# Graph message passing: eps added on GpSimd, one step's weighted sums on TensorE, and a new order on every engine

## The edit

The additions of eps (one in each step, one in the update, one in the output) go from ScalarE to GpSimd. The messages of the third step (slots 4 and 5) are no longer summed on VectorE: GpSimd makes diagonal matrices of their weights, two for each slot, and TensorE multiplies the messages by them into the PSUM region in which `agg` is transposed. The rich step's own part is multiplied once into `rich_ps` and copied three times into the bank by ScalarE, as the other steps' seeds are, in place of a product with a threefold moving operand. The lists of TensorE, ScalarE, VectorE and GpSimd are written anew, each as one sequence for a graph.

```diff
+SUMMED = 2
+        diag = sb("diag", [P, 2, 2, NH, P])
...
+        def rich_own(G):
+
+            pe = nc.tensor
+            pe.wait_ge(rankr_done, G.n)
+            pe.wait_ge(sel32_done, G.n)
+            pe.wait_ge(own_done, G.n)
+            for h in range(NH):
+                last = pe.matmul(rich_ps[:, 0, 0:O], sel32[:, G.par, h, :], own[:, G.par, h, :], start=(h == 0), stop=(h == NH - 1))
+            last.then_inc(own_r_psd, 1)
...
         def gather(G, T):
-            if T.levels is None:
-                wait(pe, gelu_done, T.s - T.bank_back + 1)
-                pe.wait_ge(sel32_done, G.n)
-                for h in range(NH):
-                    pe.matmul(pre[T.bank][:, 0:T.kn, :], sel32[:, G.par, h, :], own[:, G.par, h, :].unsqueeze(1).to_broadcast([P, T.kn, O]),
-                              start=(h == 0), stop=False, skip_group_check=True)
-            else:
-                pe.wait_ge(seed_done, (S - 1) * (G.n - 1) + T.bank + 1)
+            pe.wait_ge(seed_done, T.s + 1)
...
         def transpose_agg(G, a_end, ranks, fast=True):
                 nc.tensor.matmul(end_ps[:, 0, :, :], agg_r[:, :], sel_t[:, G.par], start=True, stop=False, skip_group_check=True)
+                nc.tensor.wait_ge(gelu_done, S * (G.n - 1) + SUMMED + 1)
+                nc.tensor.wait_ge(diag_done, 2 * G.n)
+                for a in range(2):
+                    for h in range(NH):
+                        nc.tensor.matmul(end_ps[:, 0, h, :], msg[:, SUMMED, a * NH + h, :], diag[:, G.par, a, h, :], start=False, stop=False,
+                                         skip_group_check=True)
...
         def seed(G, T):
+            if T.levels is None:
+                nc.scalar.wait_ge(own_r_psd, G.n)
+                nc.scalar.copy(pre[T.bank][:, 0:T.kn, :], rich_ps[:, 0, 0:O].unsqueeze(1).to_broadcast([P, T.kn, O])).then_inc(seed_done, 1)
...
         def square(T):
-            nc.scalar.wait_ge(ssq_done, T.s + 1)
-            kn = T.kn
-            nc.scalar.activation(var1[:, T.buf, 0:kn], ssq[:, T.buf, 0:kn], ACT.Identity, bias=eps_o[:, 0:1]).then_inc(var_done, 1)
...
         def rsqrt(T):
+            pool.wait_ge(ssq_done, T.s + 1)
+            pool.tensor_tensor(var1[:, T.buf, 0:kn], ssq[:, T.buf, 0:kn], eps_o[:, 0:kn], ALU.add).then_inc(var_done, 1)
             pool.wait_ge(var_done, T.s + 1)
             wait(pool, norm_done, T.s - T.back + 1)
             pool.tensor_tensor(rstd[:, T.buf, 0:kn], var1[:, T.buf, 0:kn], minus_half[:, 0:kn], ALU.pow).then_inc(rstd_done, 1)
...
+        def make_diagonal(G, a, at_dve):
+            pool = nc.gpsimd
+            wait(pool, *at_dve)
+            pool.wait_ge(wgt_done, G.n)
+            wait(pool, aggt_ps, G.n - 2)
+            k = LEVELS[SUMMED][a]
+            pool.tensor_tensor(diag[:, G.par, a], ident32[:, :].unsqueeze(1).to_broadcast([P, NH, P]),
+                               wgt[:, G.par, :, k:k + 1].to_broadcast([P, NH, P]), ALU.mult).then_inc(diag_done, 1)
...
         def pool_graph(g, c):
+            if there(g, c - 1):
+                make_diagonal(graph(g, c - 1), 1, dve_step(g, c, 0))
+            if there(g, c):
+                rsqrt(step(g, c, 0)[1])
+            if there(g, c):
+                rsqrt(step(g, c, 1)[1])
+            if there(g, c - 3):
+                rstd_out(graph(g, c - 3))
+            if there(g, c - 2):
+                rstd_update(graph(g, c - 2))
+            if there(g, c):
+                rsqrt(step(g, c, 2)[1])
+            if there(g, c - 2):
+                residual(graph(g, c - 2), 0, *dve_step(g, c, 2))
+            if there(g, c - 2):
+                residual(graph(g, c - 2), 1)
+            if there(g, c):
+                rsqrt(step(g, c, 3)[1])
+            if there(g, c - 2):
+                residual(graph(g, c - 2), 2, *dve_step(g, c, 3))
+            if there(g, c):
+                make_diagonal(graph(g, c), 0, dve_step(g, c, 3))
```

More of the change, by code:

```diff
@@ L283, in gnn_kernel @@
         acc_done = sem("acc_done")
+        diag_done = sem("diag_done")
         aggt_ps = sem("aggt_ps")
@@ L339, in store_y, with transpose_mask @@
             nc.sync.dma_start(out[G.b].rearrange("(h p) o -> p h o", p=P), y_out[:, G.par]).then_inc(out_written[G.par], 16)
-        def transpose_mask(G):
+        def transpose_mask(G, numbered):
             nc.tensor.wait_ge(mask_done, G.n)
             wait(nc.tensor, maskt_sb, G.n - 1)
-            wait(nc.tensor, over_done, G.r)
+            wait(nc.tensor, over_done, numbered)
             for h in range(NH):
@@ L376, in table_less, with degrees @@
             nc.tensor.matmul(tab_ps[:, :, 0:O], minus_ident[:, :], tab[:, G.par, part], start=False, stop=True, skip_group_check=True).then_inc(done, 1)
-        def degrees(G):
+        def degrees(G, copied):
             nc.tensor.wait_ge(maskt_sb, G.n)
-            wait(nc.tensor, selt_done, G.n - 2)
+            wait(nc.tensor, selt_done, copied)
             for h in range(NH):
@@ L426, in rich_products @@
             wait(pe, wgtr_done, G.n - 1)
+            wait(pe, seed_done, S * (G.n - 1))
             for jb in range(NH):
@@ L513, in update_product, with copy_mask @@
             last.then_inc(upd_ps, 1)
-        def copy_mask(G, mask_free):
+        def copy_mask(G, mask_free, sels=0):
             nc.scalar.wait_ge(maskt_ps, G.n)
+            wait(nc.scalar, selt_psd, sels)
             wait(nc.scalar, rank_psd, G.n - 1)
@@ L594, in square @@
             nc.scalar.wait_ge(pre_done, T.s + 1)
-            wait(nc.scalar, rstd_done, T.s - T.back + 1)
+            wait(nc.scalar, var_done, T.s - T.back + 1)
             for q in range(T.kn):
@@ L598, in square, with gelu, gelu_acc @@
             last.then_inc(ssq_done, 1)
[L599 to L603 removed]
+        def gelu(T, read, free):
             nc.scalar.wait_ge(shift_done, T.s + 1)
[L605 removed]
+            wait(nc.scalar, read, free)
             kn = T.kn
             nc.scalar.activation(msg[:, T.buf, 0:kn, :], pre[T.bank][:, 0:kn, :], ACT.Gelu).then_inc(gelu_done, 1)
+        def gelu_acc(T):
+            gelu(T, acc_done, T.a - KTOT + T.kn)
         def make_weights(G, t, wgt_free, width):
@@ L639, in update_square @@
             act.wait_ge(upd_ps, G.n)
+            wait(act, veps_done, G.n - 1)
             for h in range(NH):
@@ L642, in update_square @@
             last.then_inc(ssq2_done, 1)
[L643 to L650, removed]
         def out_norm(G):
@@ L688, in rstd_update, with residual @@
             pool.tensor_tensor(rstd2[:, :], veps[:, :], minus_half[:, 0:NH], ALU.pow).then_inc(rstd2_done, 1)
-        def residual(G, part, at=0):
+        def residual(G, part, at=acc_done, count=0):
             pool = nc.gpsimd
@@ L694, in wide @@
                 return v[:, :].unsqueeze(1).to_broadcast([P, NH, O])
-            wait(pool, acc_done, at)
+            wait(pool, at, count)
             if part == 0:
@@ L707, in residual @@
             ins.then_inc(y_steps, 1)
+        def make_diagonal(G, a, at_dve):
[6 more added lines that the diff above has]
+                               wgt[:, G.par, :, k:k + 1].to_broadcast([P, NH, P]), ALU.mult).then_inc(diag_done, 1)
         def rstd_out(G):
             pool = nc.gpsimd
+            pool.wait_ge(mom3_done, G.n)
+            pool.tensor_tensor(veps3[:, :], moments3[:, :, 1], eps[:, 0:NH], ALU.add).then_inc(veps3_done, 1)
             pool.wait_ge(veps3_done, G.n)
@@ L754, in extract @@
             wait(dve, weight_i_done, G.n - 1)
[L755 to L758, removed]
+            for h in range(NH):
+                dve.memset(carrier[:, 5 * h:5 * h + 1], 0.0)
+                last = dve.max(top_f[:, h, :], key_f[:, h, :])
+            last.then_inc(top_done, 1)
         def decode(G):
@@ L772, in keep_weights @@
             wait(dve, acc_done, a_free)
+            wait(dve, diag_done, 2 * (G.n - 2))
             dve.scalar_tensor_tensor(wgt[:, G.par, :, 0:8], top_f[:, :, :], 0.0, weight_i[:, :, :].bitcast(fp32),
@@ L856, in make_onehot, with norms, accumulate @@
             last.then_inc(onehot_done, 1)
+        def norms(T):
+            for q in range(T.kn):
+                norm_slot(T, q)
+        def accumulate(G, T, first, end):
+            for q in range(first, end):
+                acc_slot(G, T, q, G.n - 1 if T.levels is None else G.n - 2)
         def gen_onehot(G, T):
@@ L937, in step @@
             kn = RICH_SLOTS if LEVELS[i] is None else BASE_TILES
-            return graph(g, c), Step(n * S + i, n * KTOT + i * BASE_TILES, i, S, i, S, LEVELS[i], kn)
+            return graph(g, c), Step(n * S + i, n * KTOT + min(i, SUMMED) * BASE_TILES, i, S, i, S, LEVELS[i], kn)
         def there(g, c, i=0):
@@ L955, in pe_graph @@
         def pe_graph(g, c):
[L956 to L984, removed]
@@ L986, in act_graph @@
-        def act_graph(g, c):
[L987 to L1016, removed]
-                if i == 2 and there(g, c + 1):
-                    table_rest(graph(g, c + 1), 2, less_mid, tab_done)
```

(215 more changed lines are left out.)

58 lines of the change are left out of this document (13 added, 45 removed).

## What the kernel has to compute

```python
m_j = einsum('bnd,do->bno', x, W1[:D]);  m_i = einsum('bnd,do->bno', x, W1[D:])
pre = m_j[:, None, :, :] + m_i[:, :, None, :] + b1
msg = gelu(layernorm(pre, g1, be1), approximate=False)
agg = einsum('bijo,bij->bio', msg, adjacency)
updated = layernorm(concatenate([x, agg], -1) @ W2 + b2, g2, be2)
out = layernorm(x + updated)        # B, N, D, O = 32, 256, 128, 128; no scale or shift here
```

## Baseline

| what | value |
|---|---|
| median of three runs | 529.87 us |
| profiled execution, its own time | 527.56 us |
| its span | 525.5 us |
| TensorE (PE) busy | 450.0 us, 86% |
| VectorE (DVE) busy | 481.1 us, 92% |
| ScalarE (ACT) busy | 478.9 us, 91% |
| GpSimd (POOL) busy | 259.8 us, 49% |
| mean granted TensorE clock | 0.986 |

### Profiler output for the unedited kernel

One profiled execution on the slowest core, in us unless ns is written; L12 is line 12 of the kernel. 1 busy time (PEld: TensorE's weight loads), 2 busy tenths in 40 slices (PEclk: granted clock), 3 DMA queues, 4 the chain that ended last, 5 costly groups with the idle time before them and its releaser, 6 DMA issues. The chain is left out here.

```text
span 525.5 us, 19119 instructions
## 1 busy us (share of the span) xinstructions
PE 450.0 (86%) x5191; PEld 373.4 (71%) x5191; DVE 481.1 (92%) x2056; ACT 478.9 (91%) x2050; POOL 259.8 (49%) x319
## 2 busy tenths in 40 slices
PE   0388999999999999999999999999999999998851
PEld 0277887777878777777787777777787777787730
DVE  1659999999999999999999999999999999999981
ACT  0269999999999999999999999999999999999962
POOL 3012355554455564544554655445546555455563
PEclk9999999999999999999999999999999999999995
DMA  4011021122121111222211111222111111211101
GB/s 107 3 52 49 26 52 49 45 62 60 60 60 41 43 56 40 60 60 60 60 50 39 50 40 60 60 60 60 50 40 50 41 59 60 60 51 32 32 22 34
DMA packets 36765, 26.17 MB, mean 50 GB/s; under 512 B 2688, under 2 KB 36736, under 8 KB 36736
## 3 DMA queue, kind: packets, MB, share of 16 engines
q1 hardware_dynamic: 36736, 25.83, 17.1%
HBM read 21.63 MB, written 4.19 MB: 49 GB/s over the span
## 5 line engine op out<-in xcount | busy, mean ns | idle before, releaser
L682 POOL TENSOR_TENSOR rstd<-var,minus_half 128x4 f32<-128x4 f32 (+1 forms) x128 | 149.6, 1169 | 136.1 <-ACT var L601 136.1
L469 PEld LDWEIGHTS pre<-tab,onehot 128*128 128x128 bf16 x2880 | 169.8, 98 | 40.3 <-ACT pre L585 18.0
L469 PE MATMUL pre<-tab,onehot 128*128 128x128 bf16 x2880 | 182.7, 220 | 11.5 <-ACT pre L585 11.5
L871 DVE SCALAR_TENSOR_TENSOR pre<-pre,rstd,g1o 128x128 f32<-128x128 f32 x480 | 135.3, 348 | 2.2 <-issue 2.1
L597 ACT ACTIVATE squares<-pre 128x128 bf16<-128x128 f32 x480 | 128.6, 301 | 1.0 <-PE pre L469 0.9
L597 ACT ACTIVATION_READ_ACCUMULATOR squares<-pre 128x1 f32 x480 | 111.7, 233 | 0.0
L895 DVE SCALAR_TENSOR_TENSOR agg<-msg,wgt,agg 128x128 f32<-128x128 f32 x320 | 91.4, 342 | 0.0
L607 ACT ACTIVATE msg<-pre 128x512 f32<-128x512 f32 (+1 forms) x128 | 73.9, 578 | 0.2 <-PE pre L477 0.2
L458 PE MATMUL pre<-own,sel 128*128 128x384 f32 x128 | 49.0, 506 | 15.9 <-DVE onehot L855 12.6
L585 ACT COPY pre<-own 128x512 f32<-128x512 f32 x96 | 59.6, 621 | 0.4
L699 POOL TENSOR_TENSOR y<-upd,g2o 128x256 f32<-128x256 f32 x32 | 23.5, 735 | 70.0 <-issue 32.0
(11 more groups left out here) (167 smaller groups left out, 1053.1 us busy)
## 6 DMA issues: line engine op xcount, KB each, us to landing
adj_sb<-in_adj SPq DMA_DIRECT2D x32, 256.0 KB, 2.7
xt_sb<-in_xt SPq DMA_DIRECT2D x32, 128.0 KB, 2.4
xt_late<-in_xt SPq DMA_DIRECT2D x32, 128.0 KB, 2.1
x_sb<-in_x SPq DMA_DIRECT2D x32, 128.0 KB, 2.3
out<-y_out SPq DMA_DIRECT2D x32, 128.0 KB, 1.8
w<-in_L_gnn_W SPq DMA_DIRECT2D x2, 128.0 KB, 2.3
bias<-in_L_gnn_b SPq DMA_DIRECT2D x2, 64.0 KB, 3.7
bias<-in_L_gnn_be SPq DMA_DIRECT2D x1, 64.0 KB, 4.3
```

The source lines that it names most:

```text
L469: last = pe.matmul(pre[T.bank][:, q, :], pick, tab[:, G.par, part, jb, 0:O], start=False, stop=(jb == NH - 1 and part == 2), skip_group_ch ...
L682: pool.tensor_tensor(rstd[:, T.buf, 0:kn], var1[:, T.buf, 0:kn], minus_half[:, 0:kn], ALU.pow).then_inc(rstd_done, 1)
L871: ins = dve.scalar_tensor_tensor(pre[T.bank][:, q, :], pre[T.bank][:, q, :], rstd[:, T.buf, q:q + 1], g1o[:, :], ALU.mult, ALU.mult)
```

## On the chip

Change in run time: +1.2%.

The kernel became slower, by 1.2%. The median of four runs is 536.1 us (534.87 to 537.07) beside 530.1 us, the median of four runs of the kernel before: ratio 1.0116, 95% interval 1.0086 to 1.0147. The forecast was 503 us. The profiled execution took 534.87 us, its span is 533.1 us, and the mean granted TensorE clock is 0.986 as before.

What follows compares the result with a forecast made beforehand. VectorE and ScalarE were taken to bound the kernel together; afterwards TensorE, or all three, would. A period of 14.35 us, 0.85 less, over some 31 graphs takes 26 us off 529.9: 503 us, between 488 and 519.

Steps and rivals of the forecast that it cites:

- VectorE and ScalarE bound the kernel, and what leaves them: Steady state: VectorE 157.3 and ScalarE 158.3 of 160 us busy; per graph the change takes off 1.1 and 1.2 us.
- GpSimd's added work costs nothing: GpSimd, per graph: two diagonals and six small additions raise it from 8.2 to about 11.5 us, still not the limit.
- the term 13.8 us a graph for VectorE: VectorE's forecast need per graph after losing four accumulations of 0.29 us each, down from about 14.9 us.
- TensorE becomes the longest engine at 14.4 us: TensorE, per graph: loses 1.5 us of wide passes, gains 1.8 us of fp32 passes, so becomes longest or shares the limit.
- The strongest way to the other side: GpSimd's in-order list: diagonals and additions delay inverse square roots, period 15.7 us, about 545 us; slower was given 0.07.

## Afterwards

### Why the prediction was wrong: the work that left VectorE came back as standstill beside GpSimd

**The main cause.** VectorE's instructions stood still beside wide GpSimd operations (128 x 256 elements), and this took back all that the change removed from VectorE. The four accumulations a graph that moved to TensorE freed 36.0 us of VectorE (91.4 to 55.4 us). In the new order two kinds of wide GpSimd operation, the diagonals, which are new, and the addition of `be2`, which only moved, run beside three small groups of VectorE instructions on SBUF. These are the instruction that writes the messages' weights, the first weighted message put into `agg`, and the first put into the rich nodes' `agg_r`. With the same number, shapes and operands they grew from 29.5 to 67.9 us, 38.4 us more: some 25 us in the first two groups, 13 us in the third. VectorE, which with ScalarE set the time before (157.3 and 158.3 of 160 us busy), was as full afterwards (158.4 of 160), and the kernel went from 530.1 to 536.1 us.

**What shows it.** With only the start of the two diagonals moved, to beside VectorE's normalisations in PSUM, and all work kept, the kernel took 521.2 us, 0.9875 of the kernel before. The weight instruction fell from 577 to 181 ns, the first sums on `agg` from 462 to 284 ns, and the first sum on `agg_r`, beside the unmoved addition of `be2`, stayed long (700 and 733 ns). VectorE's idle time did not shrink (45.3 and 46.7 us), so the gain came from the length of its instructions. With the diagonals cut to one column the kernel took 516.6 us and the weight instruction 180 ns; with the addition of `be2` cut as well the kernel took 507.9 us and the first sum on `agg_r` 276 ns.

**That VectorE and ScalarE bound the kernel, and what leaves them: right in the main.** The prediction read both as full and took 1.1 us a graph off VectorE for the accumulations; 36.0 us over 32 graphs is 1.1 us. Its figures per graph are 1 to 2% high, because it counted VectorE's 40 instructions outside the graphs among those of the 32 graphs: with 63 a graph the period before was 15.0 us and not 15.2, and VectorE needed 14.7 us and not 14.9. Nothing in its argument hangs on that. ScalarE's busy time fell by 27.7 us, where 1.2 us a graph, 38 us, had been forecast. The additions that left had taken 56.3 us and the new seed takes 15.8 us (494 ns each); why the other ScalarE instructions took back the rest was not traced. ScalarE was no longer full (147.1 of 160 us), so this did not decide.

**That GpSimd's added work costs nothing, because GpSimd is not the limit: this step failed.** The sum forecast 11.5 us a graph on GpSimd, up from 8.2; it became 117.0 us over 10.6 graphs, 11.0 us. The size was about right, and the conclusion was not. The prediction treated the engines as joined by semaphores alone, and carried VectorE's other instructions over at their old lengths. What failed is the term 13.8 us a graph for VectorE: it measured 158.4 us over 10.6 graphs, 14.9 us, a little more than before the change.

The Trainium skill has the rule on the page "SBUF — State Buffer", section "Who interferes with whom": it names `tensor_scalar` among the operations that can take the shared ports, and has an instruction with two SBUF inputs contend with a GpSimd instruction that reads SBUF. By that rule the first sums (`tensor_scalar` from SBUF to SBUF) and the weight instruction (two SBUF inputs) could stall, and the normalisations, with one input in PSUM, would not. The traces agree: 577 and 700 ns against 162 and 285 ns before the change, and the normalisations at 347 ns against 348 ns. That the ports are the reason is the page's account; the runs show only which instructions wait, and beside what.

The profile of the kernel before already held the hint:

```profile
L706 POOL TENSOR_TENSOR y<-y,x_sb 128x256 f32<-128x256 f32 x32 | 23.3, 727 | 47.3 <-DVE agg L895 47.1
```

Its GpSimd waited 47.1 us before the addition of `x`, for a VectorE accumulation that delivers nothing to it. That wait set where the wide operation started: 30 of the 32 additions of `x`, and 30 of the 32 of `be2`, began during a normalisation. In that order the weight instruction took 162 ns and the first sums 278 and 285 ns; the redrawn lists put the wide operations elsewhere.

**That TensorE becomes the longest engine at 14.4 us: wrong.** It was busy 145.5 us over 10.6 graphs, 13.7 us, and its busy time rose from 450.0 to 450.3 us only. Leaving out the eight passes with the diagonals gave 532.8 us, 1.0085 of the kernel before against 1.0116 with them.

**The strongest way to the other side, that inverse square roots come late behind GpSimd's list: not what happened.** It gave about 545 us, not far from the measured 536.1, but that is chance: VectorE's normalisations waited 0.2 us in all for these roots. What was slow was VectorE itself, while it worked.

**What stays open.** The 503 us forecast for a kernel without standstill was not reached; 507.9 us was, with part of GpSimd's work left out, and there the one-hot group, VectorE's instructions that make the operand of the gathering products, was still 9 us longer than before (62.4 against 53.2 us). The standstill is not gone with the diagonals moved either: the one-hot group takes 61.8 us there, against 46.7 us with all five wide operations moved, and the first sum on `agg_r` 23.5 us against 9.1 us before the change. The other parts of the change, the moved additions of eps, the seed of the rich step and the new orders, were not run one by one. Moving all five wide operations at once gave 541.2 us: most of VectorE's standstill went (146.5 of 160 us busy), but VectorE then waited 32.4 us for the rich step's seed, which ScalarE's order, changed in the same run, had put behind an inverse root from GpSimd.

### What to carry to other kernels

Work moved to GpSimd may not be free when VectorE is the limit, although GpSimd is idle for much of the time (here it was busy 49% of the span before). For each wide GpSimd operation, look in the order of time at which VectorE instructions run beside it, and start it beside those that read and write PSUM: here the normalisations kept their 348 ns. After such a change, compare the mean duration of every unchanged VectorE group with that of before; a group that grew without idle time before it is the sign. A wait in a GpSimd list for an event that delivers no data may be there to place the operation, and has to be drawn again with the order.

### What the runs showed of the hardware

- An instruction's standstill beside another engine's operation is recorded as its own busy time. The instruction that writes the messages' weights handles 128 x 16 elements and has a median of 603 ns in the changed kernel and 161 ns before; no wait view shows the difference.
- Both sides can lose. GpSimd's diagonal takes 0.61 us beside normalisations, and also where it starts during a first sum on `agg`, which then stands still. It takes 1.28 us (median of 29) where it starts during VectorE's instruction that makes `top_bits` in SBUF, which keeps its 535 ns.
- A small GpSimd operation did not do this, though it is recorded as long. In the kernel before, 27 of the 32 weight instructions lie wholly inside an inverse square root and take 160 ns in the median. Here one takes 0.16 us inside a root of 1.05 us on 128 x 4 elements:

```profile
249.91 1.05 POOL L682 TENSOR_TENSOR rstd<-var,minus_half 128x4 f32<-128x4 f32 x1
...
250.42 0.16 DVE L773 SCALAR_TENSOR_TENSOR wgt<-top_f,weight_i 128x16 f32<-128x16 f32 x1
```

The Trainium skill's section "Who interferes with whom" on the page "SBUF — State Buffer" has the ports held for the whole instruction; for this small operation's recorded time the trace does not show that, and here the measurement decides. The diagonals cut to one column agree: they are still recorded at 483 ns in the mean, and the weight instruction, 30 times of 32 beside one, takes 180 ns. So in this case the number of elements that GpSimd moves, and not its recorded time, told which operations to keep away from VectorE.
